# Sampling's third group moved to the two PSUM banks of the turns

**Trace summary.** How to read it: one execution, slowest core, us unless ns; L and a number is a source line. 1 busy time by engine, 2 the same in 40 slices (tenths; PEclk the granted TensorE clock), 3 DMA queues, 4 the chain that set the end, 5 groups by cost and what they waited for, 6 DMA issues and landing times. The chain is left out here.

```text
span 2202.3 us, 63762 instructions
## 1 busy us (share of the span) xinstructions
PE 1992.4 (90%) x28063; PEld 1552.7 (71%) x28063; DVE 1348.6 (61%) x2064; ACT 884.2 (40%) x1685; POOL 133.4 (6%) x99
## 2 busy tenths in 40 slices
PE   6899999999999999999999997978888887888788
PEld 3576776676676776776776776966666666666688
DVE  4887786786776776776776863753433434343334
ACT  3453644544644544544544443612222222222243
POOL 3110000010010000100100000000000000000000
PEclk9899999999999999999999998999999999999999
DMA  6354364354454454354354334559999999999988
GB/s 210 93 166 133 76 170 121 88 173 107 104 157 106 107 154 111 102 159 111 98 135 105 85 88 194 210 220 418 411 417 413 415 416 417 415 414 413 403 332 332
DMA packets 122630, 484.43 MB, mean 220 GB/s; under 512 B 14064, under 2 KB 48112, under 8 KB 73200
## 3 DMA queue, kind: packets, MB, share of 16 engines
q1 hardware_dynamic: 120048, 463.52, 60.9%
q0 software_dynamic: 2304, 16.78, 1.8%
HBM read 429.65 MB, written 50.59 MB: 218 GB/s over the span
## 5 line engine op out<-in xcount | busy, mean ns | idle before, releaser
L349 ACT ACTIVATE samp<-turn_ps 128x512 f32<-128x512 f32 x624 | 347.4, 597 | 261.3 <-PE turn_ps L696 261.3
L518 DVE TENSOR_TENSOR outer<-rowh,near 128x768 f32<-128x768 f32 (+1 forms) x464 | 375.3, 869 | 102.1 <-PE turn_ps L696 102.0
L696 PEld LDWEIGHTS turn_ps<-table_ident,outer 128*128 128x128 f32 x2496 | 285.5, 141 | 149.8 <-issue 95.4
L1337 PE MATMUL l_ps<-pool,xin 128*16 128x128 f32 x8192 | 275.9, 276 | 125.8 <-DMA pool<-wspec 120.6
L696 PE MATMUL turn_ps<-table_ident,outer 128*128 128x128 f32 x2496 | 342.5, 276 | 10.2 <-DVE outer L518 8.3
L324 ACT ACTIVATE val<-v_ps 128x432 f32<-128x432 f32 (+1 forms) x408 | 199.5, 504 | 359.4 <-PE v_ps L650 350.6
L650 PE MATMUL v_ps<-samp,patch 64*64 64x144 f32 (+1 forms) x9248 | 319.0, 280 | 22.1 <-DVE val L485 14.0
L1337 PEld LDWEIGHTS l_ps<-pool,xin 128*16 128x16 f32 x8192 | 204.2, 97 | 179.0 <-DMA pool<-wspec 145.8
L650 PEld LDWEIGHTS v_ps<-samp,patch 64*64 64x64 f32 x9248 | 270.1, 133 | 79.5 <-ACT val L324 46.7
L1249 DVE COPY xin<-l_ps 128x512 f32<-128x512 f32 x128 | 88.5, 691 | 370.4 <-PE l_ps L1337 289.9
L485 DVE COPY val<-v_ps 128x432 f32<-128x432 f32 (+1 forms) x384 | 217.8, 580 | 95.0 <-PE v_ps L650 84.7
(11 more groups left out here) (109 smaller groups left out, 1965.3 us busy)
## 6 DMA issues: line engine op xcount, KB each, us to landing
pool<-wspec SPq DMA_DIRECT2D x256, 1024.0 KB, 8.7
patch<-xn_scratch SPq DMA_DIRECT2D x288, 256.0 KB, 4.6
xn<-xq SPq DMA_DIRECT2D x64, 256.0 KB, 5.5
band<-x SPq DMA_DIRECT2D x64, 256.0 KB, 2.8
xn_scratch<-stage SPq DMA_DIRECT2D x64, 256.0 KB, 5.3
x_scratch<-band SPq DMA_DIRECT2D x64, 256.0 KB, 5.2
xin<-x_scratch SPq DMA_DIRECT2D x15, 1024.0 KB, 7.2
xraw<-x SPq DMA_DIRECT2D x7, 2048.0 KB, 8.6
```

The lines of the kernel that those rows point to most:

```text
L349: act.activation(samp[:, :, 4 * k:4 * k + 4, 2 * (k % 3):2 * (k % 3) + W], turn_ps[bank(i, k)][:].rearrange("p (g r c) -> p g r c", g=DG, ...
L518: return dve.tensor_tensor(dst, rows[:, :, :, None].to_broadcast([128, n, WIN, WIN]), cols[:, :, None, :].to_broadcast([128, n, WIN, WIN]) ...
L696: ins = pe.transpose(turn_ps[bank(i, k)][:, 256 * g + 128 * j:256 * g + 128 * j + 128], src, ident[:])
L1337: ins = pe.matmul(m_ps[n % 2][32 * j:32 * j + 2 * B, q * C:(q + 1) * C], xs[n % 2][:, k, (1 - r) * B:(3 - r) * B], wt[:, k % (NB // 2), r, :],
```

**Timings so far.**

- time, median of three: 2203.98 us (2201.46 to 2207.41)
- the profiled execution's own time: 2204.2 us
- its span: 2202.3 us
- PE busy: 1992.4 us (90%)
- PEld busy: 1552.7 us (71%)
- DVE busy: 1348.6 us (61%)
- ACT busy: 884.2 us (40%)
- mean granted TensorE clock: 0.988
- sampling matmuls (L650), first to last start: 54.7 to 1333.8 us

**Reference program.**

```python
om = _grouped_conv(x, offset_w, offset_b, DG)
off = om[:, :DG * 2 * KK].reshape(B, DG, KK, 2, Ho, Wo)
mask = jax.nn.sigmoid(om[:, DG * 2 * KK:]).reshape(B, DG, KK, Ho, Wo) * 2.0
py = off[:, :, :, 0] + (ky.reshape(KK, 1, 1) * DIL + grid_y[None, :, None])
px = off[:, :, :, 1] + (kx.reshape(KK, 1, 1) * DIL + grid_x[None, None, :])
val = _bilinear_gather(xg, py, px) * mask[:, :, None]
out = jnp.einsum('bgckhw,ogck->bohw', val, w)
...
x = x + _L0_conv_ref(_gn(x), L0_conv_offset_w, L0_conv_offset_b, L0_conv_weight)
x = x + _L1_conv_ref(_gn(x), L1_conv_w1_real, L1_conv_w1_imag, L1_conv_w2_real, L1_conv_w2_imag)
```

**Change tried.** Group 2 of each full tile is written to, and copied from, `turn_ps[0]` (upper) and `turn_ps[1]` (lower). Groups 0, 1, 3, 4, 5 use the value pairs 0, 1, 0, 1, 0. `bank_free` gives the count of this tile's copies that a group waits for: 0, 0, 0, 1, 2, 4 in a full tile, where it was "all of the tile before but one", 0, 1, 2, 3, 4. In the ninth tile group 2 stays in pair 0 and waits for one copy. Sampling begins after all turned weights of its tile are copied, so the turn banks hold nothing then.

```diff
+        def value_bank(h, t, g):
+
+            return turn_ps[h] if g == 2 and t < TILES - 1 else v_ps[h][g % 3 % 2]
+
+        def bank_free(t, g):
+
+            return 6 * t + (0, 0, 1 if t == TILES - 1 else 0, 1, 2, 4)[g]
...
                     act.activation(val[t % 2][:, k0:, 0:4, 12 * g:12 * g + n],
-                                   v_ps[0][g % 2][:, 0:432].rearrange("p (k r c) -> p k r c", r=4, c=12)[:, k0:, :, 0:n], ACT.Identity).then_inc(s_v0, 1)
+                                   value_bank(0, t, g)[:, 0:432].rearrange("p (k r c) -> p k r c", r=4, c=12)[:, k0:, :, 0:n], ACT.Identity).then_inc(s_v0, 1)
...
                     dve.tensor_copy(val[t % 2][:, :, 4:8, 12 * g:12 * g + n],
-                                    v_ps[1][g % 2][:, 0:432].rearrange("p (k r c) -> p k r c", r=4, c=12)[:, :, :, 0:n]).then_inc(s_v1, 1)
+                                    value_bank(1, t, g)[:, 0:432].rearrange("p (k r c) -> p k r c", r=4, c=12)[:, :, :, 0:n]).then_inc(s_v1, 1)
...
-                        pe.wait_ge(s_v0, PRIME + 51 * b + max(6 * t + g - 1, 0))
-                        pe.wait_ge(s_v1, PRIME + 51 * b + max(6 * t + g - 1, 0))
+                        pe.wait_ge(s_v0, PRIME + 51 * b + bank_free(t, g))
+                        pe.wait_ge(s_v1, PRIME + 51 * b + bank_free(t, g))
...
-                            out = v_ps[h][g % 2][CG * d:CG * (d + 1), 0:432].rearrange("p (y r c) -> p y r c", y=3, c=12)
+                            out = value_bank(h, t, g)[CG * d:CG * (d + 1), 0:432].rearrange("p (y r c) -> p y r c", y=3, c=12)
```

More of the change, by code:

```diff
@@ L479, in lower_values @@
                         dve.tensor_copy(val[t % 2][:, 3:, 0:4, at:at + n],
-                                        v_ps[1][g % 2][:, 0:432].rearrange("p (k r c) -> p k r c", r=4, c=12)[:, 3:, :, 0:n]).then_inc(s_v1, 1)
+                                        value_bank(1, t, g)[:, 0:432].rearrange("p (k r c) -> p k r c", r=4, c=12)[:, 3:, :, 0:n]).then_inc(s_v1, 1)
                     return
```

**Outcome.** Change in run time: -1.1%.

The changed kernel takes 2178.35 us, median of 5 runs (2177.48 to 2182.47), against 2204.53 us before, also of 5 (2201.46 to 2207.41). That is 26.2 us less, a ratio of 0.9887 with a 95% interval of 0.9875 to 0.9899. The profiled execution has a span of 2175.7 us where it was 2202.3, and the same mean granted clock, 0.988.

A forecast was written before the change was run, and what follows sets the result against it. TensorE was taken to bound the kernel until about 1340 us. Pauses of 0.67 us per full tile, less 0.29 staying, save 0.38 us, times 64 about 24 us: 2181 us from 2204.53, range 2171 to 2197.

The forecast's parts named there:

- The chain of groups and copies: In TensorE's sampling, loads take 0.73 us per group, banks free after 1.75; group 2 starts at 1.35, group 5 at 3.83.
- The size: In sampling's weight loads, pauses of 0.67 us per full tile shrink to 0.29, saving 0.38 us, about 24 us over 64.
- The first doubt: Running matmuls may cover load waits: matmul rows idle 22.1 us, 14.0 for VectorE's copies; gain then about 10 us, 2194.
- The second doubt: VectorE's weights must keep up with faster sampling; it stood 102.1 us for the turns, so it has room.
- The way to slower: Denser TensorE gets a lower clock; one and a half per cent over 1280 us costs 19 us, ending at 2213 us.

**Why the prediction was right.**

**The cause.** The time went down because group 2 no longer waits for group 0's copies, so that groups 3 and 5 behind it begin earlier. An ordinary full tile's sampling fell from 4.86 to 4.48 us; 64 tiles make about 24 of the 26.2 us. With group 2's wait alone put back, in the new banks, the kernel took 2202.96 us, the time of before within a thousandth.

**The chain of groups and copies** (a group's loads take 0.73 us, a pair of banks is free about 1.75 us after its group begins, so two pairs are too few): right. In the changed kernel group 2 begins 1.32 us into the tile, group 3 at 2.06 and group 5 at 3.88; the forecast had 1.35, 2.08 and 3.83. With group 3 alone held back until two groups were copied the kernel took 2198.76 us, and with group 4 alone held back 2177.75 us: a wait costs what it moves the last group, not its own length.

**The size** (0.67 us of pauses per full tile, of which 0.29 us stay, so 0.38 us saved, some 24 us in all): 0.38 us measured, but partly by luck, as both terms were about 0.04 us too small. The pauses of an ordinary full tile were 0.40 + 0.32 = 0.72 us; the average of 0.67 us came from a total of 46.0 us that takes in the second tile of most images, with shorter pauses, and leaves out two late pauses of 2.6 us, booked in another row. The pause that stays is 0.33 us and not 0.29, because a pair comes free 1.82 us after group 3 begins and not 1.75.

The kernel gained 26.2 us, 2 us more than the 24 worked out. In the traces the difference lies in single late stages: before, three took 7.05, 7.11 and 5.46 us, because VectorE came late with its copies; after, only one stands out, with 6.28 us. The 7.05 us stage:

```profile
955.71 1.29 DVE L432 BATCH_NORM_STATS2 stats<-xraw 128x6 f32<-128x512 f32 x2 [2.02 <-DMA xraw<-x]
...
964.88 1.35 PEld L650 LDWEIGHTS v_ps<-samp,patch 64*64 64x64 f32 x48 [0.33 <-issue]
...
968.12 1.10 DVE L485 COPY val<-v_ps 128x432 f32<-128x432 f32 x2
968.82 1.29 PEld L650 LDWEIGHTS v_ps<-samp,patch 64*64 64x64 f32 x41 [2.59 <-issue]
```

VectorE had waited 2.02 us for an image's load, and the 5.46 us stage follows such a wait too, of 0.42 us. These waits differ from execution to execution, so what the two stages cost (2.8 us together) isn't owed to the change for certain. The 7.11 us stage is of another kind: it is the second tile of the last image, where no load is waited for and VectorE is still busy with bilinear weights. It is late in every trace, with 7.01 to 7.63 us where group 2 or group 3 waits for the copies as before, and 6.28 to 6.38 us in the others.

**The first doubt** (only the 14.0 us idle in the matmul rows might count, for about 2194 us): wrong as a doubt. The gain of 26.2 us is larger than that, and the busy time of the matmul rows fell by 18.5 us with no matmul less. When the last pause was taken away as well, by giving group 5 of 48 tiles idle banks, the time fell by another 12.1 us, where the matmul rows had 1.6 us of idle time left for these copies; 8.3 us of it had been won when the last sampling stage ended, in the one execution of each that was traced. The Trainium skill says in Perfetto Trace Analysis, Tensor Engine Instruction (MATMUL, LD_WEIGHTS), that the profiler estimates the end of a TensorE instruction and doesn't observe it. This case's trace agrees, with pauses of 46.0 us in the weight loads where the matmul rows showed 14.0.

**The second doubt** (VectorE must keep up; it idled 102.1 us for the turns): it kept up in the changed kernel, where that idle time is 106.7 us. But the total was the wrong thing to look at. It says nothing of the tile with the statistics, in which VectorE works without a pause. There its slack is about 0.18 us once group 5's pause is gone too, and waits for an image's load made it late in six images, which took back 4.8 us. In the trace of the kernel with group 4 alone held back, at 2177.75 us, three of these tiles were late as well; that the changed kernel's trace has no late one is in part luck.

**The way to slower** (a denser TensorE gets a lower clock, by one and a half per cent): it did not happen. The mean granted clock is 0.988 before and after, and 0.991 in the kernel with group 5's pause gone; single executions of all these kernels lie between 0.985 and 0.992, and no run shows such a fall.

**What to carry to other kernels.**

Count banks by time: when a pair comes free again only after more than two groups' work (here 1.75 us against 2 x 0.73), two pairs in turn stall the producer, and a third, even one borrowed from a buffer that is empty in that stage, pays. The Trainium skill says in Perfetto Trace Analysis, Matmuls, that matmul groups should rotate through different PSUM banks so that copying one overlaps the next; here the rotation was there before, and it was the third pair that brought 26 us. Follow the chain to the last group before pricing a wait: the same relaxed count was worth 20 us at group 3 and nothing at group 4. After the gain, look for the one tile in which a helper engine has no slack, not at its total idle time.

**What the runs showed of the hardware.**

In the sampling stage the pauses of the weight loads added up to lost time although the matmul rows hardly show them: in one tile the loads stood 0.40 us ahead of group 2, where the matmul row was idle for 0.15 us, and 0.32 us ahead of group 4, where its row shows no gap; with one pause of 0.33 us in their place the stage was 0.38 us shorter. In the kernel with group 5's pause gone, an image load that came 1.18 us late reached TensorE 13 us later (VectorE waited until 145.72 us, the weight loads paused 1.00 us ahead of 158.82), passed on by VectorE's unbroken work.
